# Last row tile routed in pieces between the products of expert tiles 0 to 2, and the expert tiles counted upwards except those of the last expert

**Profiler page.** One profiled execution on the slowest core, in us unless ns is written; L12 is line 12 of the kernel. 1 busy time (PEld: TensorE's weight loads), 2 busy tenths in 40 slices (PEclk: granted clock), 3 DMA queues, 4 the chain that ended last, 5 costly groups with the idle time before them and its releaser, 6 DMA issues.

```text
span 656.7 us, 18913 instructions
## 1 busy us (share of the span) xinstructions
PE 621.0 (95%) x5366; PEld 513.3 (78%) x5367; DVE 456.7 (70%) x1290; ACT 309.4 (47%) x562; POOL 288.3 (44%) x301
## 2 busy tenths in 40 slices
PE   1799999999999999999997989999999999999994
PEld 1589999999999999999985767777777777677772
DVE  4757676676766767768788777676776677776671
ACT  3757676676766744333342333233333343343331
POOL 3665665556556532131133434434434344434333
PEclk9999999999999999999998999999999999999998
DMA  8579797887887856466236544435434345344342
GB/s 283 178 259 323 283 311 266 278 292 246 309 277 269 295 163 238 154 204 184 70 79 162 103 70 66 64 57 79 67 55 74 54 73 77 60 67 81 51 55 32
DMA packets 84206, 103.55 MB, mean 158 GB/s; under 512 B 46093, under 2 KB 76363, under 8 KB 80843
## 3 DMA queue, kind: packets, MB, share of 16 engines
q1 hardware_dynamic: 71962, 85.78, 42.9%
q0 software_dynamic: 12064, 17.18, 14.6%
q10 hardware_dynamic: 144, 0.13, 0.1%
HBM read 74.36 MB, written 22.71 MB: 148 GB/s over the span
## 4 chain that ended last, share of the span: by engine, by line
PE 88%; DVE 4%; issue 2%; ACT 2%; DMA 2%; POOL 0%; DVEq 0%; SPq 0%; POOLq 0%; ACTq 0%
PE acc L1098 33%; PE tp L1203 22%; PE acc L1218 14%; PE tp L1083 11%; PE acc L1220 7%; DMA w2s<-in_x_dram 1%; DVE wst L837 1%; PE small L1110 1%; DVE hid L1005 1%; ACT w2s L476 1%; DMA out_dram<-adj_in,zi 1%; PE small L1120 1%; DVE adj_in L998 0%; ACT hid L482 0%; POOL out_dram L697 0%
## 5 line engine op out<-in xcount | busy, mean ns | idle before, releaser
L1098 PE MATMUL acc<-hid,adjT 128*128 128x256 f16 x2028 | 249.6, 274 | 0.0
L1098 PEld LDWEIGHTS acc<-hid,adjT 128*128 128x128 f16 x2028 | 196.0, 98 | 22.3
L1203 PE MATMUL tp<-adj_in,w1s 128*128 128x256 f16 (+1 forms) x1488 | 162.8, 266 | 2.5 <-issue 2.4
L1203 PEld LDWEIGHTS tp<-adj_in,w1s 128*128 x1488 | 138.8, 98 | 25.7 <-issue 4.7
L1218 PE MATMUL acc<-w2s,hid 128*128 x456 | 149.9, 379 | 2.5 <-issue 2.5
L697 POOL DMA_INDIRECT out_dram<-adj_in,zi x62 | 98.0, 1580 | 99.1 <-ACT adj_in L561 83.2
L872 DVE SCALAR_TENSOR_TENSOR adjT<-tp,adjT 128x640 f16<-128x640 f32 (+1 forms) x156 | 114.3, 734 | 36.7 <-ACT adjT L497 33.0
L497 ACT ACTIVATE adjT<-tp 128x640 f16<-128x640 f32 (+1 forms) x156 | 98.3, 631 | 72.8 <-PE tp L1083 71.9
L1220 PE MATMUL acc<-w2s,hid 128*128 x456 | 124.3, 273 | 0.0
L1083 PE MATMUL tp<-ident,adj_in 128*128 128x128 f32 x676 | 101.5, 277 | 18.7 <-DMA adj_in<-in_adj_dram 11.4
L547 ACT ACTIVATE hid<-adj_in 128x512 f16<-128x512 f32 x124 | 76.1, 628 | 82.4 <-DVE adj_in L998 82.1
(11 more groups left out here) (143 smaller groups left out, 422.1 us busy)
## 6 DMA issues: line engine op xcount, KB each, us to landing
adj_in<-in_adj_dram SPq DMA_DIRECT2D x24, 1663.5 KB, 8.9
wst<-in_L_ffn_W_dram SPq DMA_DIRECT2D x32, 512.0 KB, 4.3
adj_in<-in_L_ffn_b_dram SPq DMA_DIRECT2D x31, 128.0 KB, 3.5
out_dram<-xin SPq DMA_DIRECT2D x26, 128.0 KB, 3.2
xin<-in_x_dram SPq DMA_DIRECT2D x25, 128.0 KB, 2.0
x_rows<-x_rows SPq DMA_DIRECT2D x8, 260.0 KB
x_rows<-w1s POOLq DMA_DIRECT2D x7, 260.0 KB, 5.6
adj_in<-in_adj_dram SPq DMA_DIRECT2D x1, 1455.6 KB, 8.4
```

The source lines that it names most:

```text
L1098: last = nc.tensor.matmul(acc[s][:, 0, :], adjT[:, g % NBUF, av, b * P:(b + 1) * P], hid[:, blk, hv, :], start=(blk == 0 and n == 0), stop ...
L1203: last = nc.tensor.matmul(h_ps[c // 2][:, c % 2, slots], w, xT[:, s, xv, k, slots], start=(k == 0 and n == 0), stop=(k == KD - 1 and n == 2))
```

**Timings so far.**

| what | value |
|---|---|
| median of 3 runs | 659.47 us (658.91 to 661.73) |
| the profiled execution: its time, its span | 658.47 us, 656.7 us |
| TensorE matmul busy | 621.0 us, 95% of the span |
| VectorE, ScalarE, GpSimd busy | 456.7, 309.4, 288.3 us |
| mean granted clock of TensorE | 0.993 |
| granted clock, 340 to 350, 350 to 360, 380 to 400 us | 1.00, 0.83, 1.00 |
| TensorE busy in the same: 340 to 350, 350 to 360, 380 to 390 us | 7.55, 8.69, 8.55 us |
| VectorE, one chosen-expert chain of the last row tile (L943 to the end of L967) | 346.48 to 347.99 us |
| VectorE, `slot_tables`: first start, last start | 350.29, 357.01 us |
| one 128x29 step of it (L798), and start to start of the next | 0.18 us, 0.22 us |
| SyncE, eight pads: first start, issue time in all; next load of rows | 351.53, 10.51 us; 366.42 us |

**Task.**

```python
# x (3327, 256), adj (3327, 3327); 8 experts, D = 256, H = 1024, top 2
def gnn(x, A, W):
    return A @ (x * W)
def ffn(x, W1, b1, W2, b2, Wg, bg):
    gate_scores = einsum('bsd,de->bse', x, Wg) + bg
    topk_scores, topk_idx = top_k(gate_scores, 2)
    topk_weights = softmax(topk_scores, axis=-1)
    h = relu(einsum('bsd,edh->bseh', x, W1) + b1)
    expert_outputs = einsum('bseh,ehd->bsed', h, W2) + b2
    topk_out = take_along_axis(expert_outputs, topk_idx[..., None], axis=-2)
    return sum(topk_out * topk_weights[..., None], axis=-2)
x = x + gnn(layernorm(x), adj, W)
x = x + ffn(layernorm(x)[None], ...)[0]
```

**Change tried.** On TensorE, gate(25) goes into the middle of up(1), rank(25) between the two halves of down(0), and passed(25) behind the second of the eight chunks of up(2). On VectorE, choose(25) and mark(25) go ahead of hidden(1), and positions(25) behind it, still in tile 0. On ScalarE, `gate_in` goes into the middle of hidden_hi(0). Half of the pads go to ScalarE's queue. From tile 4 on, an expert's tiles are counted upwards, and only the last expert's downwards, so the tables are worked out by other steps (four more than before). The number of tiles and of half tiles stays.

```diff
@@ -432,7 +431,7 @@
                 def all_there():
                     sp.wait_ge(pads_known, 1)
-                    pad(sp, range(E))
+                    pad(sp, range(E // 2))
                     sp.wait_ge(pad_st, 16 * E)
                     for s in range(2):
                         sp.wait_ge(sent[s], 32 * PAIRS)
...
@@ -540,8 +539,8 @@
                     src = wst[:, u % 2, :] if u < KD else wst[:, u % 2, :].rearrange("p (c d) -> p c d", c=4)
                     nc.scalar.activation(dst, src, ACT.Copy).then_inc(w_hi, 1)
-                def hidden_hi(t, s):
-                    for a in range(KB):
+                def hidden_hi(t, s, chunks=range(KB)):
+                    for a in chunks:
                         act.wait_ge(h32_rdy, KB * t + a + 1)
                         need(act, y_done, NH * (t - 1))
                         nc.scalar.activation(hsp[:, s, 0, 2 * a:2 * a + 2, :], h32[:, a, :, :], ACT.Relu) \
...
@@ -565,6 +564,9 @@
                     if there(t - 1):
                         with have(t - 1) as u:
                             weigh(u, 1 - s, q + s - 1)
+                    if isinstance(t, int) and t == 1:
+                        act.wait_ge(pads_known, 1)
+                        pad(act, range(E // 2, E))
                     with have(t + 1) as u:
                         exps(u, 1 - s, q + s)
                         hidden_hi(u, 1 - s)
...
@@ -573,8 +575,9 @@
                 root(NT - 1, 1)
                 split_row(NT - 1, 1, PAIRS - 1)
                 exps(0, 0, 0)
-                hidden_hi(0, 0)
+                hidden_hi(0, 0, range(KB // 2))
                 gate_in(NT - 1)
+                hidden_hi(0, 0, range(KB // 2, KB))
                 tiles(act, tile)
             @block.gpsimd
...
@@ -735,7 +738,8 @@
                 nc.vector.memset(one_e[:, :], 1.0).then_inc(tstep, 1)
                 nc.vector.memset(taken[:, E:E + 1], 0.0).then_inc(tstep, 1)
                 nc.vector.memset(code[:, TILES:TILES + 1], 0).then_inc(tstep, 1)
-                steps[0] = 5
+                nc.vector.memset(counts_all[:, E:E + 1], 0.0).then_inc(tstep, 1)
+                steps[0] = 6
             def early_tables(dve, part):
...
@@ -785,17 +789,24 @@
                                                   over(thr[:, :], (P, E, KT), "p (z k) -> p z k"), ALU.is_gt))
                 step(dve, nc.vector.tensor_reduce(in_all, counts, axis=AX.X, op=ALU.add))
                 step(dve, nc.vector.tensor_tensor(filled[:, :], in_all, taken[:, 0:E], ALU.subtract))
-                step(dve, nc.vector.tensor_tensor(moved, in_next, taken[:, 0:E], ALU.subtract))
+                step(dve, nc.vector.scalar_tensor_tensor(in_pair, in_all[:, E - 1:E], -1.0, taken[:, E - 1:E], ALU.add,
+                                                         ALU.add))
+                step(dve, nc.vector.tensor_tensor(in_all, in_all, taken[:, 1:E + 1], ALU.subtract))
                 step(dve, nc.vector.tensor_tensor_scan(cum[:, :], one_e[:, :], filled[:, :], 0.0, ALU.mult,
                                                        ALU.add))
                 step(dve, nc.vector.tensor_tensor(ge, over(at, (P, rest, E), "p (t z) -> p t z"),
                                                   over(cum[:, :], (P, rest, E), "p (z e) -> p z e"), ALU.is_ge))
                 step(dve, nc.vector.tensor_reduce(raw, ge, axis=AX.X, op=ALU.add))
-                step(dve, nc.vector.tensor_tensor(gw, ge, over(moved, (P, rest, E), "p (z e) -> p z e"), ALU.mult))
+                step(dve, nc.vector.tensor_tensor(gw, ge, over(in_all, (P, rest, E), "p (z e) -> p z e"), ALU.mult))
                 step(dve, nc.vector.tensor_reduce(start, gw, axis=AX.X, op=ALU.add))
-                step(dve, nc.vector.scalar_tensor_tensor(start, start, in_all[:, 0:1], at, ALU.add, ALU.subtract))
-                step(dve, nc.vector.tensor_scalar(base, raw, float(CAP), -float(S), ALU.mult, ALU.add))
+                step(dve, nc.vector.scalar_tensor_tensor(start, at, taken[:, 0:1], start, ALU.add, ALU.subtract))
+
+                step(dve, nc.vector.tensor_scalar(turned[:, 0:rest], start, -2.0, in_pair, ALU.mult, ALU.add))
+                step(dve, nc.vector.scalar_tensor_tensor(turned[:, 0:rest], raw, float(E - 1), turned[:, 0:rest],
+                                                         ALU.is_equal, ALU.mult))
+                step(dve, nc.vector.tensor_tensor(start, start, turned[:, 0:rest], ALU.add))
+                step(dve, nc.vector.tensor_scalar(base, raw, float(CAP), None, ALU.mult))
                 step(dve, nc.vector.scalar_tensor_tensor(base_i[:, EARLY:TILES], start, float(S), base, ALU.mult,
                                                          ALU.add))
                 step(dve, nc.vector.tensor_scalar(e_f[:, EARLY:TILES], raw, float(E - 1), None, ALU.min))
...
@@ -804,17 +815,16 @@
-                step(dve, nc.vector.tensor_tensor(start_e, cum[:, :], filled[:, :], ALU.subtract))
-                step(dve, nc.vector.scalar_tensor_tensor(end_e, in_all, float(S), total[:, :], ALU.mult,
+                step(dve, nc.vector.tensor_copy(counts_all[:, 0:E], total[:, :]))
+                step(dve, nc.vector.tensor_tensor(apart, counts_all[:, 1:E + 1], counts_all[:, 0:E], ALU.subtract))
+                step(dve, nc.vector.tensor_tensor(gw, ge, over(apart, (P, rest, E), "p (z e) -> p z e"), ALU.mult))
+                step(dve, nc.vector.tensor_reduce(short[:, 0:rest], gw, axis=AX.X, op=ALU.add))
+                step(dve, nc.vector.scalar_tensor_tensor(short[:, 0:rest], start, float(S), short[:, 0:rest], ALU.mult,
                                                          ALU.subtract))
-                step(dve, nc.vector.scalar_tensor_tensor(end_e, end_e, float(P), start_e, ALU.is_ge, ALU.add))
-                step(dve, nc.vector.tensor_tensor(gw, over(at, (P, rest, E), "p (t z) -> p t z"),
-                                                  over(end_e, (P, rest, E), "p (z e) -> p z e"), ALU.is_lt))
-                step(dve, nc.vector.tensor_reduce(ends[:, 0:rest], gw, axis=AX.X, op=ALU.add))
-                step(dve, nc.vector.tensor_scalar(base, e_f[:, EARLY:TILES], float(1 + E), float(E - E * E), ALU.mult,
-                                                  ALU.add))
-                step(dve, nc.vector.scalar_tensor_tensor(code[:, EARLY:TILES], ends[:, 0:rest], float(E), base,
-                                                         ALU.mult, ALU.add))
+                step(dve, nc.vector.tensor_scalar(short[:, 0:rest], short[:, 0:rest], total[:, 0:1], -float(P),
+                                                  ALU.subtract, ALU.is_ge))
+                step(dve, nc.vector.scalar_tensor_tensor(code[:, EARLY:TILES], short[:, 0:rest], float(E),
+                                                         e_f[:, EARLY:TILES], ALU.mult, ALU.add))
                 step(dve, nc.vector.tensor_tensor(differs[:, 1:TILES], e_f[:, 1:TILES], e_f[:, 0:TILES - 1],
                                                   ALU.not_equal))
...
@@ -1038,7 +1048,6 @@
                         with have(t - 1) as u:
                             result(u, 1 - s, q + s - 1)
                     if isinstance(t, int) and t == 1:
-                        positions(NT - 1, 1)
                         dve.wait_ge(total_done, 1)
                         nc.vector.tensor_copy(padat[:, :], next_ps).then_inc(pads_known, 1)
                         nc.vector.tensor_tensor(total[:, :], next_ps, region[:, :], ALU.subtract) \
...
@@ -1047,12 +1056,14 @@
                         slot_tables(dve)
                     with have(t) as u:
                         weights(u, s)
+                    if isinstance(t, int) and t == 0:
+                        choose(NT - 1, 1, PAIRS - 1)
+                        mark(NT - 1, 1)
                     with have(t + 1) as u:
                         hidden(u, 1 - s)
                         which(u, 1 - s)
                     if isinstance(t, int) and t == 0:
-                        choose(NT - 1, 1, PAIRS - 1)
-                        mark(NT - 1, 1)
+                        positions(NT - 1, 1)
                 pairs(dve, body)
                 choose(NT - 2, 0, PAIRS - 1)
...
@@ -1184,17 +1195,17 @@
                     with pe.Else():
                         product((v - E).with_bounds(min_val=0, max_val=E - 1), 1)
-                def up(t, s, q, v):
-                    in_halves(t, v, lambda e, halves: up_halves(t, s, q, e, halves))
-
-                def down(t, s, v):
-                    in_halves(t, v, lambda e, halves: down_halves(t, s, e, halves))
-
-                def up_halves(t, s, q, e, halves):
+                def up(t, s, q, v, chunks=range(KH)):
+                    in_halves(t, v, lambda e, halves: up_halves(t, s, q, e, halves, chunks))
+
+                def down(t, s, v, which=range(NH)):
+                    in_halves(t, v, lambda e, halves: down_halves(t, s, e, halves, which))
+
```

(34 more changed lines are left out.)

**Effect.** About level: a run takes 0.42% less time than it did.

| kernel | median | range |
|---|---|---|
| before | 659.47 us | 658.91 to 661.73 |
| changed | 657.04 us | 656.30 to 657.83 |

Each row is of seven executions. The ratio is 0.9958, with a 95% interval of 0.9943 to 0.9973: 2.4 us less. The two profiled executions took 658.47 us (span 656.7) and 657.44 us (span 655.7), so they are only 1.0 us apart: the profiled execution of before was 1.0 us quicker than its median. Between the two profiles, 0.96 us was also lost ahead of the change: the first up product, up(0), began at 330.86 us in the profile of before and at 331.82 in the one after. So the stages are compared from that start on. By it, the profiled kernel gains 2.71 us up to the start of up(3) and 2.03 us up to the start of the last up product.

The account below looks back on a forecast made before the run. TensorE was taken as the bound, gapless except around the last row tile. Of 5.5 us to be had, new waits of 1.6 and 0.7 us left up(3) 3.4 us earlier, all kept: 656.1 us, between 654.4 and 658.2.

Parts of the forecast that it names:

- the band that had 0.46: Whole kernel: a time within 0.5% of the kernel before, chance 0.46.
- The main cause of the gain: TensorE between up(1) and up(2): idle waits of 0.88, 1.55 and 1.33 us and a lower clock behind them would go.
- The clock's part: In up(2): lower granted clock made it 6.97 us where a later one takes 5.24, 1.73 us to be had.
- The price in the middle of up(1): Gate near 339.03 us would wait for its lower halves, ready only at 340.61: a cost of 1.6 us.
- The wait ahead of up(3): TensorE ends down(1) near 359.3 us and waits 0.7 us for hidden(2)'s first bias, ending near 360.0.
- The sum: VectorE from passed counts to hidden(2): 8.44 us before, with four more table steps of 0.22 us 9.3.
- Behind that nothing should be given back: After up(3), 3.4 us earlier, no loss: counting direction alters neither tile nor half counts, and the last tile is full.
- The pads end about 5 us earlier, so the load stays ahead: Pads on two queues end about 5 us earlier, so the load of tile 4 stays ahead of its product.

**Why the prediction was right in its direction and 0.9 us too low.**

The forecast was 656.1 us, from 654.4 to 658.2, and the kernel took 657.04 us, after 659.47. It gave 0.50 to a gain of over 0.5%; the gain was 0.42%, in the band that had 0.46.

Up(n) and down(n) are the two products of expert tile n on TensorE, in the order up(0), up(1), down(0), up(2), down(1), up(3) and so on. A half tile is one with at most 128 rows, whose products are done in half.

**The main cause of the gain was named rightly.** Between up(1) and up(2) TensorE had stood idle for 0.88, 1.55 and 1.33 us, 3.8 in all, and then ran up(2) at a lower clock, in 6.97 us and not the 5.40 to 5.41 of the others. With the last row tile's marking, ranking and counting set between products, all three waits were gone, the granted clock was 1.00 over 350 to 360 us instead of 0.83, and up(2) took 5.4 us with the count inside it. TensorE then came to up(3) 2.71 us earlier, counted from the start of the expert stage, and 2.85 us in a second profile.

**The clock's part was shown by itself, and was a little smaller than forecast.** Products that nobody reads, put into the idle time of the kernel before, left up(2) at its old start and made it 5.41 us long, at a granted clock of 1.00; up(3) came 1.5 us earlier. The whole kernel with them took 656.82 us against 660.01, but the other 1.8 us of that gain came behind up(3), at the first half tile, and their cause stays open. The forecast priced the clock at 1.73 us, since it took 5.24 us for a product at full clock. That row counts from the end of the work before; by the timeline, which counts both from their starts, it is 6.97 less 5.41, or 1.56 us. In the same way it set up(3) of before at 363.48 us, where its first matmul started at 363.32, and so promised 3.4 us where its own steps give 3.2. The Trainium skill, "TensorE: Matmul & The Clock Gate", Part 1, "What's actually happening", says that a gate sets the clock between 1.2 and 2.4 GHz by how busy TensorE has been recently; the trace agrees, with half the full clock from 352 to 354 us, behind the idle time, and 1.00 with the fillers.

**The price in the middle of up(1) was sized well.** The gate was forecast to wait 1.6 us for VectorE's lower halves and waited 1.47. With the gate put behind the whole of up(1) this wait was gone, but TensorE waited 1.19 us for the places and 2.31 us ahead of up(3), and up(3) came 0.91 us later. The wait buys the earlier marks.

**The wait ahead of up(3) was mis-sized.** TensorE waits there for VectorE's first bias of tile 2, which comes behind the tables. The forecast was 0.7 us, and it was 1.22 (1.09 in the second profile). About half of the 0.5 us lies ahead of the bias: it began 9.59 us behind the count on TensorE, and not 9.3. The sum had four more table steps of 0.22 us, 0.88 in all. The tables grew by 1.11 us, from 6.72 to 7.83 between the starts of the first and the last step, for the steps did not all take the same: the one that multiplies the expert's number by `CAP` took 0.54 us in both profiles of the changed kernel, and 0.18 us as the same operation in the kernel before with the upward count, so its length is not that of the operation. And the tables began 0.15 us later behind the count, since VectorE was still busy with the result of tile 0 when the counts were there. The other half lies behind the start of the bias: up(3) began 0.95 us behind it (0.94 in the second profile), where the forecast had 0.7. Counting all experts downwards, with the shorter tables, took this wait away: up(3) came 1.38 us earlier. The Trainium skill, "VectorE: DVE Perf Modes", in the section on the errata of TRN2, says that VectorE pays a fixed cost per instruction on operands from SBUF; the trace agrees, with 0.17 us for steps of 8 elements beside 0.19 for most of 29.

**"Behind that nothing should be given back" failed.** From up(3) to the last up product the changed kernel took 268.66 us and the one before 267.98, so 0.7 us went back. The step took the number of half tiles for all that counts, and their places count too. What a half tile costs can be read from the starts of the up products around it, less 10.44 us for each full tile between them. In the changed kernel tiles 26 and 27, both halves, side by side and in the loop whose tiles are guarded by a branch, cost 17.3 us together, with waits of 0.35, 0.53, 0.66 and 1.01 us. The last two halves had cost 7.3 and 8.5 us before, one outside that loop and one in it: 1.5 us more now. Two at 8.5 would make 17.1, so most of the 1.5 us goes with the loop and little with standing side by side; no run took the two apart. The two halves in the middle of the kernel cost 6.6 us each instead of 7.1, and the first one 8.4 instead of 8.2, which makes the 0.7 us.

**What the counting direction is worth depends on the rest.** With the upward count alone, the kernel before went from 659.64 to 660.07 us, with an interval of the ratio (0.9997 to 1.0015) that holds 1: by itself the direction gains nothing. With the pieces at their new places it did count: the changed kernel with all experts counted downwards took 658.40 us against 660.01, a ratio of 0.9978 where the changed one has 0.9958 and 0.9960. It came to up(3) 1.38 us earlier and took 1.9 us more behind it: it waited 0.81 us for the rows of tile 4, and its first half tile cost 10.0 us with that wait.

**"The pads end about 5 us earlier, so the load stays ahead" held in its end, though the load came no earlier.** Pads are the blocks of empty rows that have to land ahead of the load of tile 4. Their issue ended 27.1 us behind the start of up(0), and 31.2 before: 4.1 us earlier and not 5, for ScalarE and SyncE issued four each in 4.65 and 4.57 us, but SyncE began 1.9 us later. The load of tile 4 was issued 35.54 us behind that start, and 35.56 before: SyncE then waited 5.6 us for the pads to land, where it had waited 2.6, and the DMA share rose to 0.90 over 350 to 360 us. TensorE waited for no rows. The first scatter landed late: GpSimd waited 8.82 us where it had waited 4.18 before. Yet the split was of some use. With all pads on one queue the load went out 1.6 us later than with two, TensorE came to tile 4 earlier than in the kernel before, and it waited 0.58 us for the rows; by the medians (658.73 us against 660.01) this gain is not certain.

In sum, up to up(3): 3.8 us of waits and 1.6 us of clock gone, 1.47 and 1.22 us of new waits, which makes 2.6 to 2.7 us and is 2.7 in the trace. Then 0.7 us given back leaves 2.0, where the runs measured 2.4 and 2.7. The remainder is not traced. Both intervals reach about 1 us to either side.

**What to carry to other kernels.**

Where TensorE is busy everywhere but at one joint, price the joint with what its clock loses behind it: here 3.8 us of waiting cost 1.6 us more in the product that followed. Take both lengths from the same view, for two views count a product from different starts (5.24 and 5.40 us for the same one here). Small dependent products belong between large independent ones, and a short wait placed early can cost less than the later ones it takes away: 1.47 us here, against 1.19 and 1.09. When work is reordered, look where the short tiles come to stand: with both of the last halves in the guarded loop they cost 1.5 us more than with one. And ask what the path meets next: with a wait of 1.22 us taken away, up(4) came only 0.4 us earlier, since its rows were not there.

**What the runs showed that was not expected.**

- Fillers that do nothing useful gained as much (ratio 0.9960) as the whole rearrangement (0.9958, 0.9960), with all waits for VectorE still in place. Only 1.5 us of it lies where the fillers stand.
- A wait of 1.45 us at the first `down` that is done in half was in the kernel before, and of 1.30 us in the changed kernel counted downwards. It was absent with the fillers, which altered nothing there. The first half tile cost 8.2 us before, 8.4 in the changed kernel, 8.1 in the kernel before with the upward count, 10.0 in the changed one counted downwards and 6.3 with the fillers. Behind up(3), the filler kernel took 266.16 us where the kernel before took 267.98. What makes the wait stays open.
- The start of the expert stage moved from 330.86 to 332.62 us among the profiles, in a stage that no kernel had changed in its work on TensorE. In the changed kernel the granted clock was 0.94 and 0.89 over 20 to 30 and 30 to 40 us, in the kernel before 1.00 in both. It goes the same way in the others: where both are 1.00 the stage began at 330.86 to 331.11 us, and where they are 0.89 to 0.94 at 331.49 to 332.62. The shift takes 0.96 us off the difference between the two profiled spans; whether the executions without a profile had it too was not recorded.
- One step of the tables (L809, a product of 128x29 with a fixed number) took 0.54 us in the changed kernel and 0.18 us in the kernel before with the upward count. The cause stays open.
- With two pad queues a scatter landed some 4 us later (8.82 us of waiting on GpSimd against 4.42 with one queue and the rest alike).
